# Bias and norm rows split from one partition, residuals copied into the sums' banks, and a new order of calls

## The chip, the cores and the metric

The kernel runs on all 8 NeuronCores of one Trainium2 chip (two dies, cores 0 to 3 and 4 to 7), and no core sends another anything. The metric is the device time of the slowest core, in microseconds (us). Each core has TensorE (PE: products; PEld is its loading of weights), VectorE (DVE), ScalarE (ACT), GpSimd (POOL) and SyncE (SP, which here only issues DMAs), each with its own list of instructions, which it works through in order. The engines wait for one another by semaphores.

## The reference

The input x is 4 batches of 512 rows of 256 numbers, in float32.

```
q  = x @ w_q + b_q                      # 16 heads of 128
kv = (x @ w_down + b_down) @ w_up + b_up  # latent of 64; 4 key/value heads
q, k = rotary(rmsnorm(q) * qn_w), rotary(rmsnorm(k) * kn_w)
s  = q[head 0, first 64] . k[head 0, first 64]   # causal
sel = top 64 keys of each query row by s, and the row itself
y  = softmax(30*tanh(q.k / sqrt(128) / 30) + alibi + mask(sel)) @ v
y  = y * sigmoid(y @ gate_w + gate_b)             # per head
x1 = layernorm(x + y @ w_o + b_o)
out = layernorm(x1 + gelu(x1 @ ternary(w1).T + b1) @ ternary(w2).T + b2)
```

The selection, the top 64 of each row, stands between the first projections and everything that needs the mask.

## The kernel before, in words

Each core takes one batch and every second row of it: 256 query rows in two tiles of 128, against all 512 keys. The program is written out by hand. Under `@block.tensor`, `@block.scalar`, `@block.vector`, `@block.gpsimd` and `@block.sync` stand functions for the steps, and at the end of each block a list of calls, which is the order of that engine's instructions. No scheduler moves anything.

The projections come in 13 units, in this order: q0 (head 0 of both row tiles), K0 (keys of group 0), then units 2 and 3 (heads 1 to 3 of the two row tiles), then for each further group its keys and two units of queries. `project(i)` makes unit i on PE. Its squares go to ACT (`measure`), the root of the mean to POOL (`mean_square`, `root`), the rotation to DVE or POOL (`rotated_cos`, `rotated_sin`, `rotated_sum`, `unit_scaled`), and `turn(i)` transposes it on PE.

The stages follow one another:

- **Start**: `keep_busy(n)` multiplies a tile of ones by itself, with no use of the result. `latent` makes the latent of 64 from `x_keys_T_and_w_down`, which lands in two halves. ACT and DVE split it in a high and a low part (`store_latent`, `latent_low`), both of type fp32r. `w_up` is split likewise (`up_high`, `up_low`). `project(1)` needs all four.
- **Biases**: a bias enters as one more product, of a tile of ones and a tile in which two rows hold the bias's high and low parts. Before, one DMA brings all biases as columns into 128 partitions, DVE splits them there (L916, L919), and six DMAs from on-chip memory to on-chip memory lay them out as rows (L474, L475, L482). SP waits for the split (`bias_split`) ahead of these, and everything behind them on SP's list, the rest of the query weights among it, is issued after.
- **Tables**: a DMA on ACT's queue writes the norm weights (2 KB) into all 128 partitions; DVE turns the sign of half the sine weights (`signs`) and makes eight tables (`table_rows`, L936) from them and from the cosines and sines, which another DMA brings into the tile `softcapped`.
- **Selection**: `selection_scores` on PE, `store_selection` on DVE (L972), then for each of the two row tiles 8 times MAX8 (L985) and 8 times MATCH_REPLACE (L987), all calls of `taken(tile, step)`, then `not_selected` and `own_kept` (L992, L1001). PE transposes the mask (`turn_mask`), DVE adds it to the distances (`distances`).
- **Heads**: for 16 heads `scores`, softcap and exponential (`softcap`, `biased`, `exps`), `values`, `turn_y`, `gate` and `output`, which adds each head's part of the output projection in the bank `o_ps`. `residual` adds x there by a product with the identity.
- **End**: layernorm (`statistics` to `x1_rows`), the FFN in 8 blocks (`first`, `gelu`, `hidden_high`, `hidden_low`, `second`), `second_residual`, and the second layernorm.

## Time and profile before

| | |
|---|---|
| median of 3 runs | 133.9 us (132.83 to 134.67) |
| the profiled execution | 133.93 us |
| its span, from first to last instruction, slowest core (core 4) | 131.7 us |
| spans of cores 0 to 7 | 129.8, 129.5, 131.6, 128.7, 131.7, 128.1, 129.8, 127.0 |
| granted clock of cores 0 to 7, mean | 0.972, 0.996, 0.936, 1.000, 0.961, 0.985, 0.984, 0.990 |
| PE busy, core 4 | 119.8 us, 91% of the span |
| PEld, DVE, ACT, POOL busy | 76%, 69%, 58%, 49% |
| chain of waits by engine | PE 59%, DVE 16%, issue 10%, DMA 9% |

The page shows core 4. The chain of waits is followed back from the last instruction, at each step to what released it. The granted clock is the share of its full speed that TensorE was given, where 1.00 is 2.4 GHz and 0.50 is 1.2 GHz. In the timeline a row gives the start and the length of an instruction, or of several alike with their count (x4), and in brackets how long the engine stood idle before it and what ended that. A product of two float32 operands counts as two there.

### The profile page before, as it was taken

How to read it: one execution, taken by the hardware profiler on the slowest of the kernel's cores; microseconds unless marked ns; L12 is line 12 of the kernel's file. 1: busy time of each engine (PE TensorE's matmuls, PEld its weight loads, DVE VectorE, ACT ScalarE, POOL GpSimd, SP SyncE). 2: the span in 40 equal slices, each digit the busy share in tenths (PEclk: the TensorE clock that was granted, in tenths of full speed). 3: DMA queues.
4: the chain of work that ended last, by engine and by line, in shares of the span. 5: the costliest groups of instructions: out<-in, count | busy, mean ns of one | idle time of the engine just before them, and what ended most of it. 6: DMA issues, size and time to landing. Idle time of an engine off the chain costs nothing.

```text
span 131.7 us, 2307 instructions; the slowest of 8 cores (127.0 to 131.7 us)
## 1 busy us (share of the span) xinstructions
PE 119.8 (91%) x719; PEld 100.2 (76%) x719; DVE 91.5 (69%) x234; ACT 76.0 (58%) x224; POOL 64.0 (49%) x73
## 2 busy tenths in 40 slices
PE   6739599999999999999999999999999999999940
PEld 6217575845748667899998999899999897799930
DVE  5105666069999999969979687847774855468851
ACT  3104352687888869598795687665744542516501
POOL 8300073699999999969448446535004050020020
PEclk9986855999999999999999999999999999999999
DMA  3999999993000001970000000000000000000002
GB/s 74 175 206 287 321 320 359 351 313 130 0 0 2 0 0 20 328 294 0 0 2 5 0 2 0 5 0 0 0 0 0 5 0 0 0 0 0 5 0 80
DMA packets 3899, 10.81 MB, mean 82 GB/s; under 512 B 1328, under 2 KB 1840, under 8 KB 3376
## 3 DMA queue, kind: packets, MB, share of 16 engines
q1 hardware_dynamic: 3456, 9.99, 23.6%
q10 hardware_dynamic: 432, 0.68, 3.1%
q8 instruction: 6, 0.10, 0.3%
q14 instruction: 5, 0.04, 0.1%
HBM read 10.38 MB, written 0.26 MB: 81 GB/s over the span
## 4 chain that ended last, share of the span: by engine, by line
PE 59%; DVE 16%; issue 10%; DMA 9%; SPq 1%; ACT 1%; POOLq 1%; POOL 1%
PE psum L500 53%; DVE sel_work L987 7%; DMA h_hi_lo<-biases_hi_lo 6%; DVE top L985 6%; PE psum L581 3%; DMA bias_columns<-in_small 3%; PE psum L666 3%; SPq L475 1%; DVE sel_work L972 1%; DVE bn_stats L1092 1%; POOLq L128 1%; POOL ln_rstd L1203 1%; ACT kT L789 0%; ACT rotation_terms L887 0%; SPq L474 0%
## 5 line engine op out<-in xcount | busy, mean ns | idle before, releaser
L500 PE MATMUL psum<-V_and_twos,probs 128*128 128x129 f32 x192 | 24.0, 275 | 0.0
L500 PEld LDWEIGHTS psum<-V_and_twos,probs 128*128 128x128 f32 x192 | 23.4, 192 | 0.7 <-ACT probs L821 0.2
L445 POOL TENSOR_TENSOR rotated<-rotation_terms 128x512 f32<-128x512 f32 (+2 forms) x12 | 16.1, 1349 | 9.7 <-issue 4.9
L500 PE MATMUL psum<-x_queries_T_and_w_q 128*128 128x512 f32 (+2 forms) x40 | 17.7, 569 | 0.3 <-DMA x_queries_T_and_w_q<-in_x_wq 0.3
L500 PE MATMUL psum<-w_o,y_gated 128*128 128x256 f32 x64 | 16.1, 382 | 0.1
L766 ACT ACTIVATE squares<-psum 128x128 bf16<-128x128 f32 x48 | 12.7, 291 | 5.8 <-PE psum L500 5.8
L1020 DVE SCALAR_TENSOR_TENSOR softcapped<-distance,softcapped 128x640 f32<-128x640 f32 x16 | 14.4, 902 | 1.8 <-ACT softcapped L812 1.8
L821 ACT ACTIVATE probs<-softcapped 128x640 f32<-128x640 f32 x16 | 11.8, 738 | 6.4 <-DVE softcapped L1020 6.2
L1198 POOL TENSOR_SCALAR rope_tables<-x_queries_T_and_w_q,w_half_scale 128x512 f32<-128x512 f32 x4 | 6.4, 1610 | 17.3 <-DVE w_half_scale L1039 7.2
L1184 POOL TENSOR_TENSOR rstd<-mean_squares,minus_half 128x4 f32<-128x4 f32 (+2 forms) x13 | 14.2, 1096 | 0.7
L500 PEld LDWEIGHTS psum<-w_o,y_gated 128*128 128x128 f32 x64 | 11.6, 190 | 1.8 <-DVE y_gated L1083 0.5
L500 PE MATMUL psum<-qT_hi_lo,kT_hi_lo 128*128 128x512 f32 (+3 forms) x72 | 12.8, 326 | 0.0
L500 PEld LDWEIGHTS psum<-x_queries_T_and_w_q 128*128 128x128 f32 x40 | 7.7, 215 | 6.3 <-issue 5.3
L500 PEld LDWEIGHTS psum<-qT_hi_lo,kT_hi_lo 128*128 128x128 f32 x72 | 11.2, 188 | 0.9
L1178 POOL TENSOR_SCALAR mean_squares<-sum_squares 128x4 f32<-128x4 f32 (+2 forms) x13 | 3.2, 246 | 16.2 <-ACT squares L766 15.4
L500 PEld LDWEIGHTS psum<-ones_square 128*128 128x128 f32 x56 | 9.1, 248 | 2.2 <-DVE ones_square L908 1.0
L1203 POOL TENSOR_TENSOR ln_rstd<-ln_var,minus_half 128x2 f32<-128x2 f32 x2 | 1.4, 712 | 19.3 <-DVE ln_var L1100 19.3
L766 ACT ACTIVATION_READ_ACCUMULATOR squares<-psum 128x1 f32 x48 | 10.7, 222 | 0.0
L500 PE MATMUL psum<-ones_square 128*128 128x128 f32 x56 | 9.3, 334 | 1.0 <-DVE ones_square L908 1.0
L500 PE MATMUL psum<-y_T,gate_w 128*128 128x256 f32 x32 | 9.9, 392 | 0.0
L829 ACT ACTIVATE y_T<-psum 128x256 f32<-128x256 f32 x16 | 6.1, 381 | 4.4 <-PE psum L666 4.4
L987 DVE MATCH_REPLACE8 sel_work<-top,sel_work 128x256 f32<-128x256 f32 (+1 forms) x16 | 8.6, 542 | 0.0
(115 smaller groups left out, 257.9 us busy)
## 6 DMA issues: line engine op xcount, KB each, us to landing
w_o<-in_w_o SPq DMA_DIRECT2D x1, 2048.0 KB, 17.2
x_queries_T_and_w_q<-in_w SPq DMA_DIRECT2D x2, 1024.0 KB, 7.2
x_queries_T_and_w_q<-in_x_wq SPq DMA_DIRECT2D x3, 512.0 KB, 8.7
gate_w<-in_gate_w SPq DMA_DIRECT2D x1, 1024.0 KB, 11.1
x_keys_T_and_w_down<-in_x_down SPq DMA_DIRECT2D x2, 320.0 KB, 5.6
w_up_twice<-in_w_up SPq DMA_DIRECT2D x1, 512.0 KB, 12.4
softcapped<-in_trig SPq DMA_DIRECT2D x1, 384.0 KB, 10.1
x_queries_T_and_w_q<-in_x_wq ACTq DMA_DIRECT2D x1, 384.0 KB, 11.4
```

The lines of the kernel that those rows point to most:

```text
L445: ops.tensor_tensor(s, rot[:, i % 2, 0, 0:HD * n], rot[:, i % 2, 1, 0:HD * n], ALU.add).then_inc(added[i], 1)
L500: return pe.matmul(o, lhsT, rhs, start=start, stop=stop, skip_group_check=True)
L581: m = pe.transpose(o, qn[:, i % 2, HD * n:HD * (n + 1)], ident)
L666: m = pe.transpose(yT_ps[:, P * j:P * (j + 1)], yq[:, s % 2, j, :], ident)
L766: m = nc.scalar.activation(sq[:, i % 2, HD * n:HD * (n + 1)], unit_psum(i)[:, HD * n:HD * (n + 1)], ACT.Square, accum_out=ssq[:, i, n:n + 1])
L821: nc.scalar.activation(live(pr[:, s % 2, :]), halves(capped_head(s)), ACT.Exp, scale=SOFTCAP).then_inc(probs_done, 1)
L829: nc.scalar.activation(yn[:, s % 2, :], yT_ps, ACT.Copy).then_inc(yn_done, 1)
L985: nc.vector.max(top8[:, j, :], v).then_inc(topk_link[j], 1)
L987: nc.vector.match_replace(v, top8[:, j, :], v, TAKEN).then_inc(topk_link[j], 1)
L1020: nc.vector.scalar_tensor_tensor(v, D[:].rearrange("p (k c) -> p k c", c=STEP), -slope(s) / SOFTCAP, v, ALU.mult, ALU.add).then_inc(biased ...
L1184: nc.gpsimd.tensor_tensor(rstd[:, i, 0:n], msq[:, i, 0:n], mhalf[:, 0:n], ALU.pow).then_inc(rstd_done, 1)
L1198: nc.gpsimd.tensor_scalar(below[:, 0, :], wraw[:, i, o], wscale[:, 2 + i:3 + i], None, ALU.is_lt).then_inc(compared, 1)
```

## The change

Five things change.

1. **Biases.** They land as rows in one partition each, of a tile that is free until `w_o` lands in it: `raw` is partition 0 of that tile, `raw_up` partition 64. ACT, DVE and POOL split them there (`bias_high`, `bias_low`), in six pieces. The six DMAs on chip and SP's wait for `bias_split` go. `w_o` is instead issued only after all pieces are split.
2. **Norm rows.** 2 KB land in partition 0. The signs are turned there, and a product with ones, `spread_norms`, puts the rows into all partitions of PSUM bank 6, from where `table_rows` reads them.
3. **DMA queues.** ACT issues six DMAs in place of three (up row, columns, q row, norm row, first piece of x and query weights, and the cosines and sines, which move there from SP). SP issues the halves of the keys, the first 128 columns of `w_up`, the layer row and then the query weights.
4. **Residuals.** ACT copies x into `o_ps` ahead of the first output product, and x1 goes into the second sum's banks by an ACT copy (tile 1) and a DVE addition (tile 0). The products `residual` and `second_residual` go.
5. **Order.** All four lists of calls are written anew.

```diff
+        def bias_row(kind, first, n):
+            source, tile, hi, lo = {"up": (raw_up, wB, LATENT, LATENT + LO_ROW), "q": (raw[:, Q_ROW:LAYER_ROW], brow_q, HI_ROW, LO_ROW),
+                                    "layer": (raw[:, LAYER_ROW:NORM_ROW], brow, HI_ROW, LO_ROW)}[kind]
+            return source[:, first:first + n], tile[hi:hi + 1, first:first + n], tile[lo:lo + 1, first:first + n]
...
-            sp.wait_ge(bias_split, 1)
...
-            for part in range(2):
-                sp.dma_start(brow_q[part:part + 1, :].bitcast(F32), bhl[:, part, 0:NQ // P].bitcast(F32)).then_inc(brow_in, 16)
-                sp.dma_start(wB[LATENT + part:LATENT + part + 1, :].bitcast(F32), bhl[:, part, BC:].bitcast(F32)).then_inc(bup_in, 16)
+            sp.dma_start(wup[:, 0:HD], w_up[:, 0:HD]).then_inc(wup_in[0], 16)
+            sp.dma_start(in_columns(raw[:, LAYER_ROW:NORM_ROW], LC), small[:, NSMALL + QC:NSMALL + QC + LC].unsqueeze(0)).then_inc(layer_row_in, 16)
...
+            def spread_norms():
+                pe.wait_ge(nw_signed, 2)
+                mm(nw, ones[0:1, :], nrow, True, True).then_inc(nw_spread, 1)
...
-            def residual():
-                pe.wait_ge(res_in, 16)
-                for j in range(NQT):
-                    mm(o_ps[:, DIM * j:DIM * (j + 1)], ident, res[:, j, :], False, False)
...
+            def bias_high(kind, first, n):
+                act.wait_ge(ROW_IN[kind], 16)
+                act.wait_ge(setup_dve if kind == "up" else setup_pool, 2 if kind == "up" else 3)
+                source, hi, _ = bias_row(kind, first, n)
+                nc.scalar.activation(hi, source, ACT.Copy).then_inc(bias_hi[kind, first], 1)
...
+            def residual():
+                act.wait_ge(res_in, 16)
+                act.wait_ge(copied, NU - DIRECT)
+                nc.scalar.activation(o_ps, res[:, :, :].rearrange("p j d -> p (j d)"), ACT.Copy).then_inc(residual_in, 1)
...
+            def x1_keep():
+                act.wait_ge(x1_done[1], 1)
+                nc.scalar.activation(f_ps[1], x1[:, 1, :], ACT.Copy).then_inc(x1_kept[1], 1)
...
+            def x1_keep():
+                dve.wait_ge(second_bias_in, 1)
+                dve.wait_ge(x1_done[0], 1)
+                nc.vector.tensor_tensor(f_ps[0], f_ps[0], x1[:, 0, :], ALU.add).then_inc(x1_kept[0], 1)
...
+            def bias_low(kind, first, n):
+                if kind == "up":
+                    pool.wait_ge(setup_pool, 4)
+                else:
+                    pool.wait_ge(bias_done["up", HD] if kind == "q" else bias_done["q", GROUP * HD], 1)
+                pool.wait_ge(bias_hi[kind, first], 1)
+                source, hi, lo = bias_row(kind, first, n)
+                nc.gpsimd.tensor_tensor(lo, source, hi.bitcast(F32), ALU.subtract).then_inc(bias_done[kind, first], 1)
```

ACT's list begins with `bias_high` of 896, 1536 and 512 numbers, ahead of `store_latent`; DVE splits the other three pieces (128, 128 and 384 numbers); POOL's list begins with `bias_low` of the same 896, 1536 and 512 numbers, ahead of its first `mean_square`.

At the start of PE, from the keep-busy products (of `ones_square`) to the first product of K0 (`w_up_hi_hi`), the order before is:

```order
L500 MATMUL psum<-ones_square 128x128 [waits setup_dve]
L500 MATMUL psum<-ones_square 128x128 x5
L500 MATMUL psum<-x_keys_T_and_w_down 128x512 [waits xk_in0]
L500 MATMUL psum<-x_keys_T_and_w_down 128x512 [waits xk_in1]
L500 MATMUL psum<-ones_square 128x128 [waits setup_dve]
L500 MATMUL psum<-ones_square 128x128 x5
L500 MATMUL psum<-x_queries_T_and_w_q 128x128 [waits wq_in0]
...
L500 MATMUL psum<-h_hi_lo,ones_r 128x128 [waits brow_in]
...
L500 MATMUL psum<-w_up_hi_hi,latent_T_hi_lo 128x128 [waits wup_hi,bup_in,wup_lo,lat_lo,latB_done]
```

and with the change:

```order
L511 MATMUL psum<-ones_square 128x128 [waits setup_dve]
L511 MATMUL psum<-ones_square 128x128 x5
L511 MATMUL psum<-w_o,ones_square 128x512 [waits nw_signed]
L511 MATMUL psum<-x_keys_T_and_w_down 128x512 [waits xk_in0]
L511 MATMUL psum<-x_keys_T_and_w_down 128x512 [waits xk_in1]
L511 MATMUL psum<-ones_square 128x128 [waits setup_dve]
...
L511 MATMUL psum<-x_queries_T_and_w_q 128x128 [waits wq_in0]
...
L511 MATMUL psum<-h_hi_lo,ones_r 128x128 [waits bias_done_q0]
...
L511 MATMUL psum<-w_up_hi_hi,latent_T_hi_lo 128x128 [waits wup_hi,bias_done_up0,wup_lo,lat_lo,latB_done]
```

The product of the norm rows (`w_o,ones_square`) now stands ahead of the latent, and the waits for bias DMAs (`brow_in`, `bup_in`) have become waits for splits (`bias_done`).

Just ahead of the selection's scores (`kT,qT`), PE before, from the turn of K0 (`constants,rotated`):

```order
L581 MATMUL psum<-constants,rotated 128x128 [waits kq_ready,scaled1]
L581 MATMUL psum<-constants,rotated 128x128 x3
L500 MATMUL psum<-w_up_hi_hi,latent_T_hi_lo 128x512 [waits v_ready]
L500 MATMUL psum<-w_up_lo_bias,latent_T_hi_ones 128x512
L500 MATMUL psum<-kT,qT 128x256 [waits kq_ready]
...
L500 MATMUL psum<-x_queries_T_and_w_q 128x512 [waits wq_in2,copied]
```

and with the change:

```order
L601 MATMUL psum<-constants,rotated 128x128 [waits row_tables,kq_ready,key_tables,scaled1]
L601 MATMUL psum<-constants,rotated 128x128 x3
L511 MATMUL psum<-x_queries_T_and_w_q 128x512 [waits wq_in2,copied]
L511 MATMUL psum<-x_queries_T_and_w_q 128x512
L511 MATMUL psum<-h_hi_lo,ones_r 128x512 [waits bias_done_q512]
L511 MATMUL psum<-kT,qT 128x256 [waits kq_ready]
...
L511 MATMUL psum<-w_up_hi_hi,latent_T_hi_lo 128x512 [waits v_ready]
```

A projection of 512 columns (unit 5) now stands between the turn and the scores, and the values of group 0's second tile follow them.

On DVE, from the end of the selection (`not_selected<-not_selected` is the last step of the mask) to the first biased scores (`softcapped`), the order before is:

```order
L1001 TENSOR_TENSOR not_selected<-not_selected,constants 128x256 [waits topk_link1]
L1011 SCALAR_TENSOR_TENSOR distance<-psum,distance 128x128 [waits D_in,mask_turned]
...
L1011 SCALAR_TENSOR_TENSOR distance<-psum,distance 128x128 x2
L1011 SCALAR_TENSOR_TENSOR distance<-psum,distance 128x64
L1025 TENSOR_TENSOR kT_hi_lo<-psum,kT_hi_lo 128x512 [waits kq_ready]
L1020 SCALAR_TENSOR_TENSOR softcapped<-distance,softcapped 128x10x64 [waits D_done,capped]
```

and with the change:

```order
L1045 TENSOR_TENSOR not_selected<-not_selected,constants 128x256 [waits topk_link1]
L450 TENSOR_TENSOR rotation_terms<-unrotated,rope_tables 128x8x32 [waits key_tables,added5,copied] x2
L1055 SCALAR_TENSOR_TENSOR distance<-psum,distance 128x128 [waits D_in,mask_turned]
...
L1055 SCALAR_TENSOR_TENSOR distance<-psum,distance 128x128 x2
L1055 SCALAR_TENSOR_TENSOR distance<-psum,distance 128x64
L437 TENSOR_TENSOR rotation_terms<-unrotated,rope_tables 128x512 [waits key_tables,added5,copied]
L1064 SCALAR_TENSOR_TENSOR softcapped<-distance,softcapped 128x10x64 [waits D_done,capped]
```

Two sine products of unit 7 (`rotation_terms`) now stand ahead of the distances, and the cosine product stands where the low part of the keys stood.

## Rows read from the trace of the kernel before

**Rows 1.** Stretches of core 4 (slowest): busy us by engine, granted clock, DMA, GB/s

```profile
27.90:46.90 19.00, 18.57 (x82) 11.63 (x81) 18.64 (x55) 15.65 (x72) 18.18 (x26) 1.00 0.14 51
46.90:114.50 67.60, 67.14 (x456) 61.02 (x457) 50.90 (x116) 44.58 (x99) 33.18 (x26) 1.00 0.09 32
```

**Rows 2.** Chain of waits, core 4: start us, us, what

```profile
0.72 3.85 DMA bias_columns<-in_small
...
6.74 8.33 DMA h_hi_lo<-biases_hi_lo
```

**Rows 3.** Timeline, core 4, PE: start us, us, instruction, [idle before]

```profile
15.12 0.33 PE L500 MATMUL psum<-h_hi_lo,ones_r 128*128 128x128 f32 x1 [1.35 <-DMA h_hi_lo<-biases_hi_lo]
...
15.92 0.42 PE L500 MATMUL psum<-w_up_hi_hi,latent_T_hi_lo 128*128 128x128 f32 x1
...
18.59 2.76 PE L500 MATMUL psum<-x_queries_T_and_w_q 128*128 128x384 f32 x4
```

**Rows 4.** Timeline, core 7 (fastest), PE

```profile
4.50 3.93 PE L500 MATMUL psum<-x_keys_T_and_w_down 128*128 128x512 f32 x4 [0.53 <-DMA x_keys_T_and_w_down<-in_x_down]
...
13.37 0.27 PE L500 MATMUL psum<-w_up_hi_hi,latent_T_hi_lo 128*128 128x128 f32 x1
...
14.79 1.45 PE L500 MATMUL psum<-x_queries_T_and_w_q 128*128 128x384 f32 x4
```

**Rows 5.** Timeline, core 4, DVE, inside the selection

```profile
27.94 0.43 DVE L985 MAX8 top<-sel_work 128x8 f32<-128x256 f32 x1
...
30.32 1.01 DVE L985 MAX8 top<-sel_work 128x8 f32<-128x512 f32 x2
...
32.02 0.69 DVE L985 MAX8 top<-sel_work 128x8 f32<-128x512 f32 x1
```

**Rows 6.** Timeline, core 7, DVE, its first MAX8

```profile
22.84 0.43 DVE L985 MAX8 top<-sel_work 128x8 f32<-128x256 f32 x1
```

**Rows 7.** Stretch of core 4 before the selection, columns as above

```profile
18.00:22.60 4.60, 4.60 (x9) 2.74 (x9) 2.74 (x5) 2.39 (x15) 2.53 (x4) 0.50 0.99 337
```

**Rows 8.** The same stretch of core 7

```profile
18.00:22.60 4.60, 3.71 (x26) 2.99 (x26) 0.93 (x2) 3.56 (x20) 4.27 (x7) 1.00 1.10 352
```

**Rows 9.** DMA issues, core 4: KB each, us from issue to landing

```profile
softcapped<-in_trig SPq DMA_DIRECT2D x1, 384.0 KB, 10.1
...
sel_work<-in_norm_w ACTq DMA_DIRECT2D x1, 256.0 KB, 8.1
```

**Rows 10.** DMA issues, core 7

```profile
softcapped<-in_trig SPq DMA_DIRECT2D x1, 384.0 KB, 7.5
...
sel_work<-in_norm_w ACTq DMA_DIRECT2D x1, 256.0 KB, 5.4
```

**Rows 11.** Timeline, core 4, ACT, store of the latent

```profile
10.54 0.69 ACT L860 ACTIVATE latent_T_hi_lo<-psum,bias_columns 128x512 fp32r<-128x512 f32 x1 [5.72 <-PE psum L500]
```

**Rows 12.** Timeline, core 4, DVE, ahead of the keys product

```profile
11.26 0.76 DVE L942 SCALAR_TENSOR_TENSOR latent_T_hi_lo<-psum,bias_columns,latent_T_hi_lo 64x512 fp32r<-64x512 f32 x1 [1.72 <-ACT latent_T_hi_lo L860]
12.05 1.37 DVE L936 TENSOR_TENSOR rope_tables<-softcapped,sel_work 128x256 f32<-128x256 f32 x5
...
15.19 0.28 DVE L953 TENSOR_TENSOR w_up_lo_bias<-w_up_twice,w_up_hi_hi 64x128 fp32r<-64x128 f32 x1
```

**Rows 13.** Timeline, core 4, PE: a projection, the first residual

```profile
48.82 1.88 PE L500 MATMUL psum<-x_queries_T_and_w_q 128*128 128x512 f32 x4
...
65.83 1.03 PE L500 MATMUL psum<-x_rows,constants 128*128 128x256 f32 x4
```

**Rows 14.** Timeline, core 4, POOL, heads

```profile
53.74 1.28 POOL L445 TENSOR_TENSOR rotated<-rotation_terms 128x512 f32<-128x512 f32 x1 [0.27 <-issue]
```

**Rows 15.** Timeline, core 4, DVE, heads

```profile
52.86 0.75 DVE L433 TENSOR_TENSOR rotation_terms<-unrotated,rope_tables 128x256 f32<-128x256 f32 x2
...
54.12 1.57 DVE L1020 SCALAR_TENSOR_TENSOR softcapped<-distance,softcapped 128x640 f32<-128x640 f32 x1
...
55.70 0.80 DVE L1020 SCALAR_TENSOR_TENSOR softcapped<-distance,softcapped 128x640 f32<-128x640 f32 x1
```

More of the change, by code:

```diff
@@ L330, in layer_program @@
         x1t_done = sem("x1t_done")
+        x1_kept = [sem(f"x1_kept{j}") for j in range(NQT)]
+        second_bias_in = sem("second_bias_in")
+        residual_in = sem("residual_in")
         xh_done = sem("xh_done")
@@ L754, in _ @@
[L754 to L755 removed]
+            keep_busy(6); spread_norms(); latent(0); latent(1); keep_busy(4); project(0); project(1); project(2); project(3)
+            keep_busy(4); values_of(0); project(4); turn(0); turn(1); project(5); selection_scores(0); selection_scores(1)
+            values_of(1); project(6); turn(2); values_of(2); project(7); scores(0); project(8); turn(3); turn(4); scores(1)
```

304 lines of the change are left out of this document (161 added, 143 removed).

## The prediction

> **What bounds the kernel now.** I read the spans of the cores first, then busy time by stretch of the slowest (core 4), its chain of waits, and last its timelines beside those of the fastest (core 7).
>
> The stretches [rows 1] divide core 4's span of 131.7 us. From 27.9 to 46.9 us DVE is busy 18.64 of 19.0 us: the selection, on DVE's list. From 46.9 to 114.5 us PE is busy 67.14 of 67.6 us, so nearly every product taken from PE there shortens the span. The first layernorm, the FFN and the second layernorm take the last 17.2 us.
>
> The first 27.9 us are a start of transfers and waits. The chain shows them: 3.85 us for the columns of biases to land, then 8.33 us for a bias row [rows 2]. That row is 4 KB from on-chip memory to on-chip memory, but it lands behind the large loads. PE stands 1.35 us at that bias and goes on at 15.12 us [rows 3]. The first product of K0 follows at 15.92 us on core 4 and at 13.37 us on core 7 [rows 3, 4]. From there to the first MAX8 it is 12.0 us on core 4 (to 27.94 [rows 5]) and 9.5 us on core 7 (to 22.84 [rows 6]). The granted clock explains the difference of 2.5 us: 0.50, the 1.2 GHz level, on core 4 from 18.0 to 22.6 us and 1.00, 2.4 GHz, on core 7 [rows 7, 8]. The same four products take 2.76 us on the one and 1.45 us on the other [rows 3, 4]. So the slowest core is the one whose selection begins last, for two reasons: late transfers, and a low clock after PE has stood idle.
>
> **The change, part by part.**
>
> *Biases and transfers.* The bias chain of 8.33 us goes, and SP no longer holds the query weights back behind it. The broadcast of the norm weights, 256 KB, goes too. It took 8.1 us to land on core 4 and 5.4 on core 7, and on the same two cores the cosines and sines took 10.1 and 7.5 us [rows 9, 10]. I read the broadcast as what makes core 4's transfers late, since nothing else in the list is so small for so long a time; so I expect core 4's transfers to come near core 7's. The rows show no transfer of a row in 128 pieces of 16 to 64 bytes from outside. The nearest row is the columns' 3.85 us [rows 2], the far bound the on-chip rows' 8.33 us. I take 3.9.
>
> What ends last is then another chain. The norm row is the fourth issue on ACT, at about 2.0 us (three issues of some 0.4 us after 0.7), and lands near 5.9. Two sign changes later, at about 6.2, PE can spread it. Four latent rows of 512 columns took 3.93 us on core 7 [rows 4], so the spread, which counts as two such rows, costs 2.0 us at that pace, and the latent 3.9: together they end at 12.1 us, or near 10.1 if the latent runs at twice the pace. ACT's store of the high part, 0.69 us [rows 11], DVE's `latent_low` of 0.76, five tables of 1.37 together and `up_low` of 0.28 [rows 12] follow in a line, 3.1 us. The tables also need the cosines and sines. They are now issued at about 3.3 us; with core 7's 7.5 us they land at 10.8, in time. So K0's first product comes between 13.2 and 15.2 us. I take 13.7, near the lower end, because core 7's PE was past the slow pace by the time of its next products. Against core 4's 15.92 that gains 2.2 us.
>
> *Clock.* PE is now busy almost without a gap from 6.2 to 12 us, and its long wait for the biases is gone. I therefore take core 7's 9.5 us to the first MAX8, not core 4's 12.0: 2.5 us gained, the least certain term.
>
> *Order before the scores.* A projection of 512 columns moves between the turn of K0 and the scores. Its four products take 1.88 us [rows 13]. Part of it lies beside ACT's store of the keys, for which the scores wait anyway, and the values that filled that gap before move behind. The bounds are 0 and 1.9 us; I take 0.6.
>
> First MAX8: 13.7 + 9.5 + 0.6 = 23.8 us, against 27.94: **-4.1 us**.
>
> *Splits.* ACT's three take perhaps 3.5 us after its table load, POOL's three 6.9 us (2944 numbers at 1.28 us for 512 [rows 14], an estimate). Both lie beside the wait for the norm row and the latent. If POOL's cover is gone, its first `mean_square` starts up to 1 us late, which the next products hide.
>
> *Selection.* Two MAX8 of different tiles next to each other take 1.01 us, while the two lengths alone are 0.43 and 0.69, or 1.12: 0.11 us is saved by alternating [rows 5]. Before, eight steps follow a step of the same tile, now one: 7 x 0.11 = **-0.8 us**.
>
> *After the selection.* Two sine products, 0.75 us together [rows 15], stand ahead of the distances. PE's turn of the mask covers part, and PE has a projection and a head's scores to do. Bounds 0 and 0.75; I take **+0.4 us**. The order of the other calls among the heads I cost at nothing, since PE is 99% busy there and its work is the same; each microsecond for which the new order leaves PE idle would add to the span.
>
> *Residuals.* The first costs PE four rows of 128x256, 1.03 us with the modelled end and some 0.9 as a step in the list [rows 13]: **-0.9 us**, hidden nowhere since PE bounds. ACT's copy of 512 columns in its place lies in ACT's idle time (busy 44.58 of 67.6 us [rows 1]). The second is taken from a place where PE waits for ACT's split of x1 anyway, and the ACT copy now stands ahead of that split: 0, between -0.4 and +0.4.
>
> Sum: -4.1 - 0.8 + 0.4 - 0.9 = -5.4; span 126.3 us. The profiled execution took 133.93 us for its span of 131.7, and is 0.03 us from the median, so 2.2 us come on top: **128.5 us**.
>
> **A rule against the change.** In the heads stage a DVE instruction with two on-chip operands took 1.57 us, begun while POOL's addition of 512 columns ran, and an equal one 0.80 us shortly after [rows 14, 15]. DVE waited for POOL's instruction to end. POOL's splits are longer than that addition, and DVE has its own splits and `up_low` to do beside them.
>
> **The rivals.**
>
> 1. *The splits block each other* (0.10). By the rate above POOL's split of 1536 numbers takes 3.5 us; if ACT's high parts come at 5.8 and 7.3 us, POOL is busy from 5.8 until about 12.7. `up_low`, wanted near 13.4, would wait at most for the last piece of 1.3 us, and DVE's early splits, worth up to 2 us, are over before `latent_low`. Price 0 to 1.3 us: 129.8 us. The Trainium skill, page "SBUF — State Buffer", section "Who interferes with whom", states such a rule: a DVE instruction with two SBUF inputs and a GpSimd instruction that reads SBUF exclude one another, and whichever issued first holds the shared ports to its end. By that rule, with which the two rows agree, the sum would be 129.8 us rather than 128.5.
> 2. *The clock falls all the same* (0.20). PE still waits for the latent's split, from about 11 to 13 us, and five of eight cores lost their clock at such a place (their means are 0.985 or less). One such core sets the time. Then core 4's 12.0 us hold from K0 on: +2.5, 131.0 us, and 131.5 with a later K0.
> 3. *Transfers as late as before* (0.10). The cosines and sines now stand on ACT's queue behind the query weights. If they take core 4's 10.1 us from about 3.3, they land at 13.4, K0 comes at 15.2, and the gain of 2.2 shrinks to 0.7: 130.0 us. In this case the change of the transfers does not do what it says.
> 4. *Slower: the layer row* (0.07). ACT waits for the layer row, the fourth DMA on SP's queue, ahead of `store_latent`; behind it stand the latent's split, K0 and everything else. If that row lands as the on-chip rows did, 8.33 us after an issue at 2.6, it comes at 10.9 and costs little. At 15.1 us, where that bias row landed, K0 comes at 18.9 (0.7 us of ACT's split of 512 numbers, then 3.1), PE has stood idle for 6 us and the clock falls, so the first MAX8 comes at 18.9 + 12.0 + 0.6 = 31.5 and the time is 136.2 us. It passes the time before from a landing near 12.8 us on. For it speaks that two large loads stand ahead on the same queue; against it, that PE's first latent row waited for the same two and began at 4.5 and its last ended by 8.4 us on core 7 [rows 4].
> 5. *All better* (0.08). Core 7's state on all cores, K0 at 13.2, nothing lost before the scores or after the selection: 22.7 for the first MAX8, 127.0 us, and with the FFN's 0.4 some 126.6.
>
> **How the numbers follow.** The forecast as summed has 0.45. Its own bounds are 127 and 130.5 us. The predicted time is 128.5. The range takes in rival 5 at its lower end, with half a microsecond for orders that fit better than thought, and rival 2 with a later K0 at its upper: 126.0 to 132.5 us. What it leaves out is rival 4 and parts of 2 and 5. A measurement of this kernel tells some 2% from no change; 2% faster is under 131.2. The forecast and rivals 1, 3 and 5 lie below it (0.73), and half of rival 2 (0.10); as much is taken off again for stalls in the new order that no row shows. 2% slower is over 136.6, which about half of rival 4 reaches: faster 0.73, within 2% 0.23, slower 0.04.
>
> **What would show it.** The first MAX8 of the slowest core near 23.8 us, K0's first product near 13.7, the norm row's product before 6.5. From the first MAX8 to the mask about 18.2 us rather than 19.0; from there to the first statistics about 67.1 rather than 67.6. A granted clock of 0.50 between 12 and 20 us on the slowest core would show rival 2, a long DVE split beside POOL's rival 1, ACT idle on the layer row rival 4. The prediction is wrong if PE stands idle for over 1 us among the heads, or if the first MAX8 is later than 26 us.

## The result, and the profile after

| | before | changed |
|---|---|---|
| median of the runs | 133.94 us | 147.14 us (147.28, 145.73, 147.38, 147.01) |
| ratio | | 1.101 [1.092, 1.109] |
| the profiled execution, its longest span | 133.93, 131.7 | 147.28, 145.5 (core 6) |
| PE, DVE, ACT, POOL busy on the slowest core | 91, 69, 58, 49% | 89, 68, 55, 48% |

The forecast was 128.5 us. Two things hide in the 13 us, and the spans of the cores part them (view of all cores: span, mean granted clock):

```profile
core 0: 144.1 us, clock 0.862
core 1: 144.4 us, clock 0.837
core 2: 130.5 us, clock 0.976
core 3: 132.0 us, clock 0.998
core 4: 131.4 us, clock 0.987
core 5: 132.0 us, clock 0.967
core 6: 145.5 us, clock 0.842
core 7: 145.2 us, clock 0.863
```

Four cores need 130.5 to 132.0 us, near the slowest core of before (131.7); two pairs of cores need 13 us more. The page's row of the granted clock in 40 slices of core 6 shows where it falls, and the stretches of the same core give its value (columns as in [rows 1]):

```profile
PEclk9955999999998888888888888888888888888887
```

```profile
27.00:43.00 16.00, 14.11 (x61) 8.81 (x59) 13.89 (x41) 13.16 (x61) 15.26 (x20) 1.00 0.18 66
43.00:46.00 3.00, 3.00 (x17) 2.64 (x16) 3.00 (x11) 1.98 (x10) 2.84 (x5) 0.84 0.00 0
60.00:114.00 54.00, 54.00 (x324) 50.23 (x323) 34.13 (x79) 30.82 (x60) 17.29 (x14) 0.81 0.02 8
```

Core 4, the last stretch:

```profile
60.00:114.00 54.00, 53.98 (x369) 49.70 (x369) 40.55 (x90) 34.20 (x68) 17.11 (x14) 1.00 0.00 1
```

From about 43 us, inside the selection, core 6 has 0.81 of full speed, neither the 1.2 nor the 2.4 GHz level, and keeps it. PE is full on both cores, but gets 324 products done where core 4 does 369. A product of V and the probabilities takes 308 ns on core 6 (its page's groups) and 276 on core 4 (the groups of that core):

```profile
L511 PE MATMUL psum<-V_and_twos,probs 128*128 128x129 f32 x192 | 28.3, 308 | 0.0
```

```profile
L511 PE MATMUL psum<-V_and_twos,probs 128*128 128x129 f32 x192 | 24.0, 276 | 0.4 <-ACT probs L834 0.4
```

The stage from the mask to the first statistics takes 79.3 us on cores 0, 1 and 6 and 68.2 on core 4; with another us from there to the end (18.3 in place of 17.3) that is 12 of the 13. The Trainium skill, page "TensorE: Matmul & The Clock Gate", section "Seeing it yourself", tells of a peak-current limit at 13/16 of the clock, for a whole die in dense work of its cores. The value agrees with the row's 0.81. But here it took pairs of cores (0-1, 2-3, 4-5, 6-7), and most executions none; that this limit is the cause is not shown.

Each of the first four executions of the changed kernel lost one to two pairs in this way. All times below, unless counted otherwise, are of executions in which no pair fell, so that stages can be compared.

Without the fall the changed kernel takes 135.3 to 135.8 us, as medians of three later comparisons (ratios 1.013 [1.007, 1.018], 1.020 [1.017, 1.023], 1.010 [1.005, 1.014]): 1 to 2% slower, not 4% faster. The stages, of the slowest core of a profiled execution, us (in the first profile of the change the slowest cores have the low clock; core 4 stands for the others, of which cores 3 and 5 end 0.6 us later):

| kernel, core | K0's first product | to first MAX8 | first MAX8 | to mask | to statistics | rest | span |
|---|---|---|---|---|---|---|---|
| forecast | 13.7 | 10.1 | 23.8 | 18.2 | 67.1 | 17.2 | 126.3 |
| before, 4 | 15.9 | 12.0 | 27.9 | 19.0 | 67.6 | 17.2 | 131.7 |
| changed, first profile, 4 | 15.9 | 11.7 | 27.6 | 18.3 | 68.2 | 17.3 | 131.4 |
| changed, later profile, 4 | 17.9 | 11.7 | 29.6 | 18.3 | 68.2 | 17.6 | 133.7 |
| parts_alone_c, 1 | 18.4 | 11.5 | 29.9 | 18.9 | 67.3 | 17.5 | 133.6 |
| order_alone_c, 0 | 15.6 | 13.0 | 28.6 | 18.3 | 69.0 | 17.4 | 133.3 |
| dve_splits, 4 | 16.6 | 11.7 | 28.3 | 18.3 | 68.2 | 17.3 | 132.1 |
| late_project5, 1 | 16.9 | 11.0 | 27.9 | 21.3 | 70.0 | 17.6 | 136.9 |
| best1, 2 | 13.7 | 12.6 | 26.3 | 19.1 | 67.5 | 17.5 | 130.4 |
| best2, 7 | 14.6 | 10.0 | 24.6 | 19.9 | 70.0 | 17.6 | 132.2 |

**Why K0 comes no earlier.** PE at the start of core 4 of the changed kernel (timeline, columns as in [rows 3]):

```profile
6.33 2.07 PE L511 MATMUL psum<-w_o,ones_square 1*128 1x512 f32 x2 [2.36 <-DVE w_o L969]
8.33 3.78 PE L511 MATMUL psum<-x_keys_T_and_w_down 128*128 128x512 f32 x4
...
15.92 0.30 PE L511 MATMUL psum<-w_up_hi_hi,latent_T_hi_lo 128*128 128x128 f32 x1 [1.80 <-DVE w_up_lo_bias L997]
...
16.83 1.50 PE L511 MATMUL psum<-x_queries_T_and_w_q 128*128 128x384 f32 x4
...
22.62 0.66 PE L601 MATMUL psum<-constants,rotated 128*128 128x128 f32 x4 [0.20 <-DVE rotated L469]
24.24 1.98 PE L511 MATMUL psum<-x_queries_T_and_w_q 128*128 128x512 f32 x4 [0.96 <-ACT unrotated L793]
...
26.38 1.55 PE L511 MATMUL psum<-kT,qT 64*128 64x256 f32 x4
```

The norm product at 6.33 and the latent's end at 12.1 are the forecast's. But 12.1 was its slow case, in which K0 comes at 15.2; the 13.7 that it took needs the latent faster. The latent's four rows take 3.78 us, like products of 512 columns at 24.24 only 1.98; both stretches read a granted clock of 1.00, so why the early ones are slow no run here shows. DVE waits for the latent's split until 12.87, and then for the cosines (timeline of DVE, and the DMA issue behind it):

```profile
7.07 1.99 DVE L992 CAST w_up_hi_hi<-w_up_twice 128x128 fp32r<-128x128 f32 x1
12.87 0.76 DVE L986 SCALAR_TENSOR_TENSOR latent_T_hi_lo<-psum,bias_columns,latent_T_hi_lo 64x512 fp32r<-64x512 f32 x1 [3.82 <-ACT latent_T_hi_lo L883]
14.36 1.21 DVE L980 TENSOR_TENSOR rope_tables<-softcapped,psum 128x128 f32<-128x128 f32 x5 [0.74 <-DMA softcapped<-in_trig]
15.49 0.28 DVE L997 TENSOR_TENSOR w_up_lo_bias<-w_up_twice,w_up_hi_hi 64x128 fp32r<-64x128 f32 x1
...
16.89 0.34 DVE L957 CAST h_hi_lo<-w_o 1x384 fp32r<-1x384 f32 x1
17.16 0.27 DVE L450 TENSOR_TENSOR rotation_terms<-psum,rope_tables 128x128 f32<-128x128 f32 x1
17.46 0.55 DVE L963 TENSOR_TENSOR h_hi_lo<-w_o,h_hi_lo 1x384 fp32r<-1x384 f32 x1
```

```profile
softcapped<-in_trig ACTq DMA_DIRECT2D x1, 384.0 KB, 10.4
```

The cosines and sines, issued at 3.84 behind 384 KB of queries and weights on ACT's queue, need 10.4 us (14.27) and not core 7's 7.5 [rows 10]. The tables wait 0.74 us for them, `up_low` stands behind five tables, and K0 behind `up_low`: 15.2 becomes 15.92.

**Why the slowest core is later still.** The same kernel in another execution (after_again), core 4, POOL and then DVE:

```profile
6.79 2.06 POOL L1233 TENSOR_TENSOR w_up_lo_bias<-w_o,w_up_lo_bias 1x896 fp32r<-1x896 f32 x1 [2.44 <-ACT w_up_lo_bias L878]
8.93 3.49 POOL L1233 TENSOR_TENSOR h_hi_lo<-w_o,h_hi_lo 1x1536 fp32r<-1x1536 f32 x1
12.49 1.26 POOL L1233 TENSOR_TENSOR bias_rows_hi_lo<-w_o,bias_rows_hi_lo 1x512 fp32r<-1x512 f32 x1
```

```profile
7.02 1.98 DVE L969 TENSOR_SCALAR w_o<-w_o 1x64 f32<-1x64 f32 x2 [2.19 <-DMA w_o<-in_norm_w]
...
9.16 3.40 DVE L963 TENSOR_TENSOR w_up_lo_bias<-w_o,w_up_lo_bias 1x128 fp32r<-1x128 f32 x1
12.60 1.30 DVE L963 TENSOR_TENSOR h_hi_lo<-w_o,h_hi_lo 1x128 fp32r<-1x128 f32 x1
```

The two sign changes take 1.98 us together; where POOL is idle they take 0.28. A subtraction of 128 numbers takes 3.40 in place of 0.28. Each ends within 0.2 us of the end of a split of POOL. On this core the norm row landed 0.2 us after POOL had begun, so the norm product starts at 9.05 and not 6.33, and the latent, K0 and the first MAX8 come 2 us late. Here the cosines hold up nothing: they land at 14.2, and the latent's split ends at 16.4. In each profiled execution of the changed kernel one or two of eight cores are struck like this, and without a fall it is such a core that ends last.

### The profile page after: what moved, and what is told of

Same layout as the page of the kernel before. It is cut to its first block, busy times and chain, and to the rows that moved or that the text cites. A ratio compares the mean times of both kernels' runs of the same rounds, so it can differ in the third digit from the quotient of the medians.

```text
span 145.5 us, 2307 instructions; the slowest of 8 cores (130.5 to 145.5 us)
## 1 busy us (share of the span) xinstructions
PE 129.7 (89%) x709; PEld 109.1 (75%) x709; DVE 98.4 (68%) x239; ACT 79.4 (55%) x229; POOL 70.2 (48%) x76
## 4 chain that ended last, share of the span: by engine, by line
PE 69%; issue 11%; POOL 7%; DMA 3%; DVE 3%; ACT 3%; ACTq 1%; POOLq 1%; DVEq 0%
PE psum L511 62%; PE psum L601 4%; PE psum L686 3%; DMA w_o<-in_norm_w 3%; POOL rstd L1247 2%; POOL rotated L461 2%; POOL rotation_terms L450 1%; POOL mean_squares L1241 1%; ACT unrotated L793 1%; DVE rope_tables L980 1%; ACT squares L780 1%; DVE bn_stats L1135 1%; POOLq L128 1%; POOL ln_rstd L1265 0%; ACT latent_T_hi_lo L883 0%
## 5 line engine op out<-in xcount | busy, mean ns | idle before, releaser
L511 PE MATMUL psum<-V_and_twos,probs 128*128 128x129 f32 x192 | 28.3, 308 | 0.0
L511 PEld LDWEIGHTS psum<-V_and_twos,probs 128*128 128x128 f32 x192 | 27.6, 223 | 0.6
L461 POOL TENSOR_TENSOR rotated<-rotation_terms 128x512 f32<-128x512 f32 (+2 forms) x12 | 14.5, 1211 | 13.4 <-DVE rotation_terms L450 9.4
L511 PE MATMUL psum<-w_o,y_gated 128*128 128x256 f32 x64 | 19.5, 439 | 0.0
L511 PE MATMUL psum<-x_queries_T_and_w_q 128*128 128x512 f32 (+2 forms) x40 | 16.6, 541 | 1.3 <-ACT unrotated L793 1.3
L511 PEld LDWEIGHTS psum<-w_o,y_gated 128*128 128x128 f32 x64 | 13.5, 223 | 2.1 <-DVE y_gated L1126 0.2
L1064 DVE SCALAR_TENSOR_TENSOR softcapped<-distance,softcapped 128x640 f32<-128x640 f32 x16 | 13.7, 867 | 1.4 <-ACT softcapped L825 1.4
L511 PE MATMUL psum<-qT_hi_lo,kT_hi_lo 128*128 128x512 f32 (+3 forms) x72 | 14.3, 355 | 0.0
L511 PEld LDWEIGHTS psum<-qT_hi_lo,kT_hi_lo 128*128 128x128 f32 x72 | 12.8, 221 | 0.8
L511 PE MATMUL psum<-y_T,gate_w 128*128 128x256 f32 x32 | 11.5, 447 | 0.0
L780 ACT ACTIVATION_READ_ACCUMULATOR squares<-psum 128x1 f32 x48 | 10.8, 235 | 0.0
L601 PE MATMUL psum<-constants,rotated 128*128 128x128 f32 x48 | 8.3, 297 | 1.8 <-POOL rotated L461 1.6
L601 PEld LDWEIGHTS psum<-constants,rotated 128*128 128x128 f32 x48 | 6.3, 152 | 3.8 <-POOL rotated L461 1.8
```

The source lines that it names most:

```text
L461: ops.tensor_tensor(s, rot[:, i % 2, 0, 0:HD * n], rot[:, i % 2, 1, 0:HD * n], ALU.add).then_inc(added[i], 1)
L511: return pe.matmul(o, lhsT, rhs, start=start, stop=stop, skip_group_check=True)
L601: m = pe.transpose(o, qn[:, i % 2, HD * n:HD * (n + 1)], ident)
L780: m = nc.scalar.activation(sq[:, i % 2, HD * n:HD * (n + 1)], unit_psum(i)[:, HD * n:HD * (n + 1)], ACT.Square, accum_out=ssq[:, i, n:n + 1])
L1064: nc.vector.scalar_tensor_tensor(v, D[:].rearrange("p (k c) -> p k c", c=STEP), -slope(s) / SOFTCAP, v, ALU.mult, ALU.add).then_inc(biased ...
```

## The experiments

The kernels of a group ran on one chip, together with the kernel before, whose median, of all its executions, was 133.75, 134.1, 133.15, 133.97 and 134.13 us in the five groups. Where they name theories of the clock's fall, theory 1 is the stop of 1.6 us that PE makes at `turn(4)` amid the selection, theory 2 that all cores do the same at the same time, theory 3 the new order of the selection's steps.

**First group: which part lets the clock fall, and what each costs.**

late_turn4:
```diff
-turn(3); turn(4); scores(1); project(9); project(10); values_of(3); scores(2)
+turn(3); scores(1); project(9); project(10); values_of(3); turn(4); scores(2)
```


> The changed kernel with one call moved on PE: turn(4) goes from right behind turn(3) to behind values_of(3), where its operand from POOL has long been there; PE's idle 1.6 us at 36 to 38 us goes. Theory 1 (all cores stop at that wait and start together, and the granted clock falls to 0.81 within 5 us of the restart): the clock stays at 1.00 on all cores and the time is 132 to 134 us. Theory 2 (which parts or order make it does not matter here, the clock falls because all cores now reach the dense stage close together): two pairs of cores still fall to 0.81 near 43 us and the time is 145 to 147 us, less about 1 us.

old_topk, the selection's steps as before:
```diff
-taken(0, 0); store_selection(1, False); store_selection(1, True); taken(0, 1); taken(1, 0); taken(0, 2); taken(1, 1)
+taken(0, 0); taken(0, 1); taken(0, 2); store_selection(1, False); store_selection(1, True); taken(0, 3); taken(1, 0)
```


> The changed kernel with the selection's steps on DVE in the order of before, eight of them behind a step of the same tile instead of one. Theory 3 (DVE, denser in the selection, adds the activity that makes the clock fall): clock 1.00, 133 to 135 us. Theories 1 and 2: still 0.81 on two pairs, 146 to 148 us, since only 0.8 us of DVE time changes.

new_parts_old_order, the changed functions and DMAs with the lists of calls of before (its PE list here):
```diff
-keep_busy(4); values_of(0); project(4); turn(0); turn(1); project(5); selection_scores(0); selection_scores(1)
+keep_busy(4); turn(0); project(4); turn(1); values_of(1); selection_scores(0); selection_scores(1); project(5)
```


> All mechanisms of the change (bias rows, norm rows, DMA queues, residual copies) with the orders of calls of before. If the order makes the clock fall (theory 1 or 3, or another place in the order): clock 1.00 and about 131 to 134 us. If the mechanisms do it by bringing the cores closer together (theory 2): 0.81 on two pairs and 144 to 147 us.

old_parts_new_order, the reverse: before's functions in the new order.


> The mechanisms of before with the orders of calls of the change. If the order makes the clock fall (theory 1 or 3): 0.81 on two pairs, 145 to 148 us. If the mechanisms do it (theory 2): clock 1.00 but for the falls to 0.50 at the start, and 133 to 135 us.

Measured: 135.47 (1.013 [1.006, 1.020]), 135.48 (1.017 [1.010, 1.024]), 135.27 (1.014 [1.007, 1.021]), 136.0 (1.020 [1.012, 1.027]). No pair fell in any of the 16 executions, and the changed kernel itself was not on this chip: nothing follows for the theories. What follows is for the times: the order alone is slower, the parts alone are slower, and the two together no worse than either. With the old steps the selection takes 18.9 us, with the new 18.3.

**Second group: the start, part by part,** with the changed kernel beside it.

> The changed kernel itself, unaltered, beside variants of it. If the clock's fall to 0.81 belongs to this program (theory 1: the stop at turn(4)): two pairs of cores at 0.81 from about 43 us in every run, 145 to 147 us. If it belongs to the chip or the moment of the first runs (theory 5, new: the same program falls on one chip and not on another): 1.00 after the start and 135 to 137 us, 1 us above the variant with turn(4) later.

trig_early (late_turn4 besides), where SP issues the cosines and sines right behind the keys:
```diff
+sp.dma_start(trig_in.rearrange("p c n h -> p (c n h)"), trig).then_inc(trig_loaded, 16)
-act.dma_start(trig_in.rearrange("p c n h -> p (c n h)"), trig).then_inc(trig_loaded, 16)
+act.dma_start(xwq[:, KD * TQ + WQ_AT[1]:KD * TQ + WQ_AT[2]], ...).then_inc(wq_in[1], 16)
```


> The variant with turn(4) later, and the cosines and sines back on SP's queue right behind the keys, with the second piece of query weights on ACT's queue instead. Theory (the transfer of the cosines and sines is what K0's first product waits for): they land near 10 instead of 14.3 us, K0's first product is then bound by the latent's split and comes at about 15.1 instead of 15.9, time 0.8 us under the variant's 135.5. Rival (the latent, held back by the norm rows' product, ends last anyway): K0 within 0.2 us of 15.9, no gain.

latent_first (late_turn4 besides):
```diff
-keep_busy(6); spread_norms(); latent(0); latent(1); keep_busy(4)
+keep_busy(6); latent(0); latent(1); spread_norms(); keep_busy(4)
```


> The variant with turn(4) later, and the latent's products ahead of the norm rows' product on PE. The latent ends near 8 instead of 12 us, the norm rows near 10. Theory (the cosines and sines end last): K0 stays at 15.9 us, no gain, 135.5 us. Rival (the latent ends last): K0 near 13, 132.5 us.

both_early: the two together, and the layer row's split on DVE in place of POOL.


> Both of these edits at once, and POOL's split of the layer row given to DVE, so that POOL is free 1.3 us sooner. If the transfer and the latent are two covers of each other: K0's first product near 12.5 us, first MAX8 near 24 us on the slowest core, 130.5 to 132 us. If POOL's roots bound what follows: first MAX8 not under 26 us, 133 us or more. If the clock's fall comes with an earlier start of all cores (theory 2): 0.81 on two pairs and 140 us or more.

Measured: the changed kernel 135.51 to 135.82 in three executions and 145.2 to 147.5 in three others, each of which lost a pair, so one program on one chip does both, which neither theory of its expectation had; trig_early 135.74 (1.013 [1.008, 1.018]); latent_first 135.81 (1.013 [1.007, 1.019]; 1 of 4 lost a pair); both_early 134.05 (1.000 [0.996, 1.004]; 3 of 12). With trig_early the cosines land at 7.4 to 8.7 us, but now the norm row lands while POOL splits, on all eight cores: a sign change takes 0.34 to 2.02 us in place of 0.18, the norm product starts at 9.0 on all, K0 at 17.5 to 17.9. With latent_first the latent no longer waits, but the cosines do land last (12.7 to 14.7). K0 comes at 16.6 at the latest, 1.3 us sooner, but the first MAX8 of the slowest core no sooner (30.0): on all eight cores the granted clock falls to 0.50 in the wait ahead of K0 or behind it, and on core 4 the first MAX8 comes 13.6 us after K0 in place of 11.7. PE, and the stretch behind it, core 4:

```profile
16.39 0.45 PE L511 MATMUL psum<-w_up_hi_hi,latent_T_hi_lo 128*128 128x128 f32 x1 [2.65 <-DVE w_up_lo_bias L998]
```

```profile
14.00:22.00 8.00, 5.61 (x15) 4.12 (x16) 7.69 (x20) 3.14 (x18) 4.07 (x6) 0.50 1.02 357
```

That is rival 2 of the prediction. Only both edits bring K0 (13.8 to 15.5) and the first MAX8 (28.0 at the latest, from 29.6) forward, and with them the time by 1.7 us (from 135.8). So with trig_early alone the blocked norm row covers the gain, and with latent_first alone the cosines and the clock do. What the layer row's split on DVE adds to both_early no run tries alone.

**Third group: POOL's splits, and a better version.**

> The changed kernel once more, on the same chip as the three below, to count in how many executions a pair of cores falls to a granted clock of 0.81 (7 of 10 so far; 0 of 28 of the kernel before). Without a fall 135.5 to 136 us, with one 145 to 147.

> All mechanisms of the change with the orders of before, again, now beside the changed kernel on one chip. Theory 6 (the new order makes the fall to 0.81): no execution falls, 135 to 135.7 us in all. Theory 2 (the mechanisms, which bring the cores together, make it): falls in about as many executions as the changed kernel itself.

dve_splits, the changed kernel with POOL's three splits (first line, POOL's list) on DVE behind `up_high` (second line, DVE's):
```diff
-bias_low("up", HD, 2 * NK - HD); bias_low("q", GROUP * HD, NQ - GROUP * HD); bias_low("layer", 0, 2 * DIM)
+up_high(); bias_low("up", HD, 2 * NK - HD); bias_low("q", GROUP * HD, NQ - GROUP * HD); bias_low("layer", 0, 2 * DIM); latent_low()
```


> The changed kernel with POOL's three splits of bias rows done by DVE instead, between the first copy of w_up and the latent's low part. Theory 7 (POOL's splits of one partition hold up DVE's signs and short splits: 2.0 to 3.5 us in place of 0.2 to 0.3, and on the cores where this hits the signs, the norm rows' product and K0 come 2 us late): no DVE instruction before 12 us takes over 1.8 us, the first product of a query bias comes before 13.5 us on all cores, POOL's roots come 1 to 2 us sooner, and the slowest core's first MAX8 falls from 29.6 to 27.5 us or less: 133.5 us. Rival (transfers alone hold the start): first MAX8 within 0.5 us of the changed kernel's.

best1: trig_early's queues, latent_first, all splits on DVE behind `up_low`, ACT's splits of 1536 and 512 behind `store_latent`; from the first turn on the calls of before, except the alternating selection.


> Put together: splits all on DVE, latent ahead of the norm rows, latent stored ahead of the long splits on ACT, cosines and sines on SP behind the keys, the orders of before from the first turn on, with the selection's new order of tiles. If start and order are what the change lost: first MAX8 near 23 to 25 us on the slowest core, mask to statistics 67.3 us, 129 to 131.5 us. If the clock falls more readily the closer the cores are together (theory 2): 0.81 in some executions, 140 us and more in those.

Measured: 135.43 (1.020 [1.017, 1.023]; 1 of 7 lost a pair), new parts in the old order 135.37 (1.019 [1.016, 1.022]), dve_splits 133.99 (1.009 [1.007, 1.012]), best1 132.25 (0.994 [0.991, 0.997]; 1 of 12). DVE in dve_splits, core 4, has the same instructions as above without POOL beside them:

```profile
7.38 0.28 DVE L969 TENSOR_SCALAR w_o<-w_o 1x64 f32<-1x64 f32 x2 [2.16 <-DMA w_o<-in_norm_w]
...
8.15 0.28 DVE L963 TENSOR_TENSOR h_hi_lo<-w_o,h_hi_lo 1x128 fp32r<-1x128 f32 x1
...
9.83 1.75 DVE L963 TENSOR_TENSOR h_hi_lo<-w_o,h_hi_lo 1x1536 fp32r<-1x1536 f32 x1
```

No DVE instruction is stretched, DVE does the split of 1536 in half of POOL's 3.49 us, and the kernel gains 1.4 us: the blocking is shown as a cause, with its price. The first MAX8 of the slowest core came at 28.3, not at the 27.5 expected: its norm row lands at 7.4. best1, with the causes found so far mended, beats both kernels, by 0.6% of before, but misses the 131.5 us expected of it. Its K0 comes at 11.5 to 14.5, its first MAX8 at 24.7 to 26.3, and on the core that ends last PE is always busy at a granted clock of 0.50 (core 2):

```profile
10.00:18.00 8.00, 8.00 (x30) 6.42 (x29) 7.28 (x17) 3.45 (x15) 2.49 (x3) 0.50 0.98 339
```

**Fourth group: the changed kernel and its two halves again,** on one chip.

> The changed kernel, as the measure for the three beside it on one chip. So far 8 of 17 executions had a pair of cores at 0.81 (4 of 4, 3 of 6 and 1 of 7 on three chips), the kernel before 1 of 45. Expected here: 2 or more of 6; with none, the count of the three others says nothing.

> The mechanisms of before with the orders of the change. Theory 6 (the order makes the falls): falls in about as many executions as the changed kernel. Theory 2 (the mechanisms, by bringing the cores together): none or nearly none. Without a fall 135.5 to 136.4 us: the order alone costs 1.4 us after the mask.

> The mechanisms of the change with the orders of before (0 of 10 falls so far). Theory 6: none or nearly none again. Theory 2: as many as the changed kernel. Without a fall 135 to 135.6 us.

> The changed kernel with turn(4) later, so that PE has no stop of 1.6 us inside the selection. Theory 1 (the stop and the common restart make the falls): none. Theory 6 with another place in the order: as many as the changed kernel.

Measured: 135.3 (1.010 [1.005, 1.014]; no fall in 12), 136.16 (1.017 [1.011, 1.023]; one fall in 6), 135.48 (1.011 [1.007, 1.016]; 0 of 6), 135.42 (1.013 [1.009, 1.017]; 0 of 12). The changed kernel did not fall here, so none of the theories can be tested by leaving a part out.

**Fifth group: what takes back the start.**

late_project5 (dve_splits besides):
```diff
-turn(0); turn(1); project(5); selection_scores(0); selection_scores(1); values_of(1)
+turn(0); turn(1); selection_scores(0); selection_scores(1); project(5); values_of(1)
```


> dve_splits with one call of PE's list moved: project(5) back behind the two selection scores. Theory A, the moved projection sets the first MAX8 (it waits for a copy that waits for POOL's third root, and then takes 2 us): from K0's first product to the first MAX8 10.0 to 10.4 us in place of 11.7, the slowest first MAX8 near 26.9 in place of 28.3, and 132.6 us in place of dve_splits' 133.99. Rival B, the keys' store or POOL's roots set the first MAX8 whichever way the projection stands: 11.5 us and more, 133.8 to 134.2 us.

best2 (best1 besides; its PE list, the other lists as its expectation says):
```diff
-spread_norms(); keep_busy(4); project(0); project(1); project(2); project(3); keep_busy(4); values_of(0); turn(0); project(4); turn(1); values_of(1); selection_scores(0); selection_scores(1); project(5)
+spread_norms(); project(0); project(1); project(2); project(3); keep_busy(4); turn(0); turn(1); selection_scores(0); selection_scores(1); values_of(0); project(4); values_of(1); project(5)
```


> best1 with the chain to the scores cleared: no keep-busy products ahead of project(0), both turns and the selection scores right behind project(3), values_of(0), project(4), values_of(1) and project(5) behind the scores; on DVE the split of 896 before the signs and up_low_rest and the split of 1536 behind unit_scaled(1); on ACT measure(1) before up_high; on POOL root(1) before the sum of unit 0, and the layer row's split behind root(3). Theory A, what stands between K0 and the scores sets the first MAX8 and PE has room for the moved products in its idle time of the selection: slowest first MAX8 23.5 to 24.5 in place of 26.3, time 130.0 to 130.8 in place of best1's 132.3. Rival B, PE is full: the products moved behind the scores come back between the first MAX8 and the first statistics, which take 1 to 2 us more than best1's 86.6 (19.1 and 67.5): 131.5 to 132.5. Rival C, the granted clock of 0.50 comes back in the gap before the turns: 132 and more.

Measured: 137.93 (1.028 [1.024, 1.032]) and 133.76 (0.997 [0.995, 1.000]). Both do at the start what theory A says: K0 to MAX8 falls from 11.7 to 10.3 us on four cores of late_project5 (11.0 on the one that ends last), and best2's first MAX8 comes at 22.3 to 24.6. Both lose it behind, and late_project5 more than it won, which no theory said. The stretches from the first MAX8 to the mask and from there to the statistics, of best1 (core 2) and best2 (core 7):

```profile
26.30:45.40 19.10, 18.62 (x82) 11.63 (x81) 19.03 (x55) 15.32 (x71) 18.36 (x26) 1.00 0.19 70
45.40:112.90 67.50, 67.10 (x454) 60.30 (x454) 51.01 (x117) 45.44 (x102) 33.56 (x27) 1.00 0.09 32
```

```profile
25.00:44.00 19.00, 16.50 (x78) 10.99 (x78) 18.97 (x53) 14.46 (x69) 18.41 (x23) 1.00 0.34 126
44.00:112.00 68.00, 67.50 (x455) 59.79 (x454) 50.92 (x115) 46.08 (x108) 36.27 (x32) 1.00 0.08 32
```

In best1 PE is busy 18.62 of 19.1 us of the selection, as before [rows 1], whose order it has there. best2 has moved three steps of PE's work behind the scores, yet PE is idle 2.5 us there (1.5 of it waiting for POOL, 1.0 for an ACT copy), and the work comes back behind the mask: rival B, and dearer than it said. In late_project5 the mask itself comes late: DVE at its end, core 1,

```profile
45.44 1.48 DVE L1037 TENSOR_SCALAR not_selected<-sel_work 128x256 bf16<-128x256 f32 x2
46.84 2.36 DVE L1046 TENSOR_TENSOR not_selected<-not_selected,constants 128x256 bf16<-128x256 bf16 x2
```

where the second row takes 0.75 us before and in best1: POOL's long instructions now stand beside it. And the projection had filled a wait. Without it PE stands idle 1.73 us for the keys' store on five cores, and on four of them the granted clock falls to 0.50 behind it; PE, and the stretch, of core 1:

```profile
26.21 2.92 PE L511 MATMUL psum<-kT,qT 64*128 64x256 f32 x4 [1.73 <-ACT kT L803]
29.06 3.78 PE L511 MATMUL psum<-x_queries_T_and_w_q 128*128 128x512 f32 x4
```

```profile
26.00:33.00 7.00, 6.79 (x9) 3.01 (x10) 4.68 (x14) 1.97 (x12) 5.46 (x8) 0.51 0.45 154
```

With the clock at 1.00 the two rows take 1.55 us (core 4) and 1.98. The four cores need 20.2 to 21.3 us from MAX8 to the mask; core 4, which waits as long and keeps its clock, needs 18.0, but loses as much behind the mask (71.6 us). How the loss divides between the clock and POOL no run separates.

## Why the prediction was wrong, point by point

For the 147.14 us on record the step that failed is the stage from the mask to the statistics: the sum took 67.1 us for it at a full clock, and at a granted clock of 0.81 it takes 79.3 on the cores that end last. What made the clock fall stays open. Without the fall two other steps failed, the time of K0 and the order among the heads, "costed at nothing"; both are measured below. The prediction's own two signs of being wrong came true too: the first MAX8 comes later than 26 us, and PE stands idle for over 1 us among the heads.

- **Biases, transfers, K0 (-2.2 us forecast, +2.0 measured on the core that ends last).** Failed, in sizes. The chain of norm row, signs, spread, latent, split and tables is the one forecast. But from its bounds, 13.2 to 15.2, the prediction took 13.7, and the latent ran at the slow pace to its end: 1.5 us. The norm row was to land near 5.9 and landed at 7.0: 1.1 us. The signs took 1.98 us and not 0.3: 1.7 (next point). Together that is 18.0, and K0 came at 17.9. On cores where the signs were not held up, "they land at 10.8, in time" failed as well: rival 3 (0.10) named the place and gave 13.4; on core 4 of the first profile it was 14.27, for 0.7 us. I had taken a duration from another queue and applied it to one with 384 KB ahead.
- **Splits (0, rival 1 up to 1.3 us).** Failed. I looked for POOL's split at `up_low` and dismissed DVE's early work as "over before `latent_low`". It struck earlier: at the signs, for which the norm product, the latent and all behind wait, for 2.0 us on the core that ends last; moving it off POOL gave 1.4. The rule of the Trainium skill, page "SBUF — State Buffer", section "Who interferes with whom", holds in these rows (whoever issues first keeps the other out to its end), for one partition as for 128, and for the TENSOR_SCALAR (1.98 us) and the CAST (1.99, 0.23 without POOL), which have one input on chip. The rate of [rows 14] gives 7.4 us for the 2944 numbers and 3.8 for 1536, not the 6.9 and 3.5 written; POOL took 6.8 and 3.49.
- **Clock (-2.5).** Right for the core that ends last: the granted clock of core 4 is 1.00 up to the first MAX8, and four products of 384 columns take 1.50 us, not 2.76 [rows 3]. One or two other cores of each profile still fell to 0.50 between K0 and the scores. The gain is not seen in the time, since the next two points use it up.
- **Moved projection (+0.6).** Mis-sized: 1.4, the difference of 11.7 and 10.3 in late_project5. It also waits 0.96 us, for an ACT copy that waits for POOL's third root. That it keeps PE busy ahead of the scores, and the clock up, was not in the forecast.
- **Not in the sum.** Between K0 and the scores stand DVE's own pieces of 384 numbers, 0.34 and 0.55 us, in the middle of the rotations. The parts in the old order need 10.4 us from K0 to MAX8 with a clock of 1.00, core 7 before 9.5: 0.9 us, which fits these two rows (argued, not tried). With 1.4 for the projection it uses up 2.3 of the clock's 2.5.
- **Selection (-0.8).** Right but for the size: 19.0 to 18.3, and 18.9 with the old steps back.
- **Mask to statistics (-0.5).** Failed: +0.6. The halves part it, each within 0.2 us on all eight cores of its profile: 67.6 us before, 67.3 with the new parts alone, 69.0 with the new order alone, 68.2 with both. So the residuals, forecast at -0.9, gave 0.3 in the old order and 0.8 in the new one, and the order, costed at nothing but the +0.4, took 1.4 or 0.9. The condition "each microsecond for which the new order leaves PE idle" came true in the first two heads (PE, core 4):

```profile
50.52 1.61 PE L511 MATMUL psum<-V_and_twos,probs 128*128 128x129 f32 x12 [0.43 <-ACT probs L834]
...
52.38 0.63 PE L601 MATMUL psum<-constants,rotated 128*128 128x128 f32 x4 [0.25 <-DVE qT_hi_lo L1069]
...
55.31 0.66 PE L601 MATMUL psum<-constants,rotated 128*128 128x128 f32 x4 [0.47 <-POOL rotated L469]
```

  These are 1.15 us of the stage's idle 1.2; it was 0.46 before [rows 1].
- **Sum, without a fall.** Later profile against before: +1.7 to the first MAX8, -0.7, +0.6, +0.4 at the end (17.2 to 17.6 on the cores of before already): +2.0, 133.7 against 131.7.
- **The clock at 0.81.** No row of before shows it in the profiled execution, and no rival had it. It is about 12 of the 13 us on record, and it is not a property of the changed kernel alone: 8 of its 29 executions fell, 2 of 84 of before. The changed kernel fell in 4 of 4 in the first measurement, 3 of 6 in the second group, and 1 of 19 in the third and fourth (one chip), where before fell in 0 of 4, 0 of 17, and 2 of 39. In the first two the difference is hardly chance, on the last chip there is none.

**What stays open** is why the changed kernel fell more in the first two. The stop at `turn(4)` is not needed for it: both_early, which has it moved, fell in 3 of 12, and latent_first in 1 of 4. Cores that run in step seem not to be enough: the spans of trig_early's profiled execution lie within 133.0 to 133.9 us, and none of its 4 executions fell, which is few. The order alone fell in 1 of 10, the parts alone in 0 of 16, dve_splits in 0 of 6, best1 in 1 of 12, but mostly on a chip where the changed kernel itself hardly fell. The halves would have to run beside the whole where the whole falls each time.

## What to carry to other kernels

Before work is put on an idle engine, look at what its neighbour does in that time: here POOL's splits on one partition cost nothing themselves, but held DVE's sign change of 0.3 us for 2 us, with the latent behind it. An order that leaves PE full is fitted to all its neighbours: of a call that moves, count which stage loses its filling, not only which gains, and look at the clock behind the gap that it leaves. Where two causes delay the same step, mending either shows nothing; test them together before giving one up. And a difference of 10% that comes with a clock on pairs of cores is to be looked for in the spans of all cores first, and to be taken again on another chip.

## What the runs showed of the hardware

- A granted clock of 0.81 on pairs of cores, in the profiled execution from about 43 us to the end, with no effect on the length of instructions of DVE, ACT and POOL (DVE's low part of a head's queries 0.69 us on core 6 as on core 4).
- A split on one partition takes as long as one on 128: POOL's subtraction of 512 numbers 1.26 us on one partition, 1.28 for an addition on 128 [rows 14].
- DMAs of one row in pieces of 16 to 64 bytes into one partition land 3.3 to 4.0 us after their issue on core 4 of the first profile (3.8 to 4.8 in after_again), near the 3.85 of the columns [rows 2]; each issue takes 0.55 to 0.62 us of ACT's time, 0.2 more than taken, which makes the fourth come at 2.61 and not 2.0.
